# Half of a normalisation moved to ScalarE, and low parts computed later on VectorE

**Profile.** The page is one execution under the profiler, slowest core; times in us unless marked ns, Lnnn a source line. Parts: engine busy times, 40 slices in busy tenths (PEclk is TensorE's granted clock), DMA queues, the critical chain, the costliest instruction groups (busy, mean ns, idle before and its releaser), DMA issues.

```text
span 831.8 us, 13610 instructions
## 1 busy us (share of the span) xinstructions
PE 719.2 (86%) x4941; PEld 435.0 (52%) x4941; DVE 730.5 (88%) x1541; ACT 637.3 (77%) x859; POOL 64.1 (8%) x84
## 2 busy tenths in 40 slices
PE   4489979999899989899799998999798997999685
PEld 3233477336753378334773367533683346733485
DVE  2579998999899997999889988899989998899776
ACT  2579778895988768896788958888588966889374
POOL 0001001010001001010010101001010100101000
PEclk9789999999999979999999988999999998999779
DMA  8944385254643466143852547434671438414100
GB/s 264 216 100 78 70 183 130 50 95 96 165 89 64 76 153 152 39 89 74 180 126 53 96 93 168 91 63 77 142 159 42 89 67 187 103 33 94 27 0 26
DMA packets 42513, 85.29 MB, mean 103 GB/s; under 512 B 6608, under 2 KB 24016, under 8 KB 42448
## 3 DMA queue, kind: packets, MB, share of 16 engines
q1 hardware_dynamic: 31216, 46.48, 23.6%
q0 software_dynamic: 10368, 37.75, 22.2%
q10 hardware_dynamic: 864, 0.20, 0.2%
HBM read 8.92 MB, written 4.19 MB: 16 GB/s over the span
## 4 chain that ended last, share of the span: by engine, by line
PE 33%; DVE 33%; ACT 16%; issue 9%; DMA 6%; SPq 3%; ACTq 0%; DVEq 0%; POOLq 0%
ACT p_sb L451 6%; DVE p_sb L752 6%; PE ps_rest L587 6%; PE ps_u L575 6%; DVE e_sb L752 6%; PE ps L555 6%; PE ps L658 5%; PE ps_u L670 5%; ACT p_sb L445 5%; DMA acc<-u_sb 4%; DVE stats L790 4%; DVE u_sb L744 3%; SPq L264 3%; DVE z L834 2%; DVE u_sb L814 2%
## 5 line engine op out<-in xcount | busy, mean ns | idle before, releaser
L752 DVE SCALAR_TENSOR_TENSOR p_sb<-p_sb,clip_t 128x1024 f32<-128x1024 f32 x184 | 215.5, 1217 | 2.6 <-ACT p_sb L409 2.6
L409 ACT ACTIVATE p_sb<-ps 128x1024 f32<-128x1024 f32 x184 | 178.6, 1028 | 10.1 <-PE ps L555 10.1
L555 PE MATMUL ps<-q_st,k_st 128*128 128x512 f32 x512 | 164.1, 433 | 22.7 <-DMA k_st<-u_sb 9.7
L555 PEld LDWEIGHTS ps<-q_st,k_st 128*128 128x128 f32 x512 | 85.2, 191 | 131.3 <-ACT p_sb L409 77.4
L575 PE MATMUL ps_u<-p_sb,v_sb 128*32 128x512 f32 x736 | 122.4, 597 | 13.1 <-DVE acc L744 8.3
L670 PE MATMUL ps_u<-u_sb,p_sb 128*128 128x128 f32 x1024 | 128.9, 281 | 0.0
L670 PEld LDWEIGHTS ps_u<-u_sb,p_sb 128*128 128x128 f32 x1024 | 125.0, 198 | 1.2
L587 PE MATMUL ps_rest<-p_sb,ones 128*32 128x512 f32 x736 | 122.6, 598 | 0.0
L658 PE MATMUL ps<-ident,p_sb 128*128 128x128 f32 x512 | 74.1, 291 | 32.5 <-ACT p_sb L451 31.7
L445 ACT ACTIVATE p_sb<-p_sb,sd_col 128x1024 f32<-128x1024 f32 x64 | 72.9, 1140 | 33.9 <-DVE row_max L861 33.9
L752 DVE SCALAR_TENSOR_TENSOR e_sb<-e_sb,clip_t 128x1024 f32<-128x1024 f32 x72 | 85.8, 1218 | 11.0 <-ACT e_sb L409 11.0
(11 more groups left out here) (104 smaller groups left out, 824.7 us busy)
## 6 DMA issues: line engine op xcount, KB each, us to landing
acc<-u_sb POOLq DMA_DIRECT2D x40, 512.0 KB, 4.5
q_st<-u_sb SPq DMA_DIRECT2D x128, 128.0 KB, 2.4
k_st<-u_sb SPq DMA_DIRECT2D x128, 128.0 KB, 2.4
xb_sb<-rows POOLq DMA_DIRECT2D x16, 512.0 KB, 5.0
xb_sb<-x_sb POOLq DMA_DIRECT2D x16, 512.0 KB, 6.3
x_sb<-in_x SPq DMA_DIRECT2D x8, 512.0 KB, 4.2
out_dram<-u_sb SPq DMA_DIRECT2D x16, 256.0 KB, 2.3
u_sb<-in_adj SPq DMA_DIRECT2D x4, 512.0 KB, 8.1
```

Source lines behind the costliest of these rows:

```text
L409: act.activation(slot(g), ps[g % 2][:], ACT.Exp, scale=SCALE).then_inc(exp_ready, 1)
L555: mm = pe.matmul(ps[g % 2][:, s], k_st[:, h, j * P:(j + 1) * P], q_st[:, h, s], start=True, stop=True)
L752: dve.scalar_tensor_tensor(out=slot(g), in0=slot(g), scalar=LO, in1=clip_t[:, j, :], op0=ALU.max, op1=ALU.min).then_inc(probs_ready, 1)
```

**Starting point.**

| what | value |
|---|---|
| time, median of 3 runs (lowest to highest) | 836.59 us (835.28 to 836.88) |
| the profiled execution's own time / its span | 833.59 / 831.8 us |
| VectorE busy | 730.5 us (88%) |
| TensorE busy (matmuls) | 719.2 us (86%) |
| ScalarE busy | 637.3 us (77%) |
| chain that ended last | PE 33%, VectorE 33%, ScalarE 16%, issue 9%, DMA 6% |
| line 475, ScalarE 128x128 from PSUM with a column as scale | 0.37 us for one |

**Reference program.**

```python
def _layernorm(x, eps=1e-05):
    m = jnp.mean(x, -1, keepdims=True); v = jnp.var(x, -1, keepdims=True)
    return (x - m) / jnp.sqrt(v + eps)

# first layer
out = ctx @ Wo.T + bo + x
mu = mean(out); var = mean(square(out - mu))
out = (out - mu) * rsqrt(var + EPS) * gamma + beta
x = _layernorm(x + out)
# second layer
Wh = x @ W
e = leaky_relu(Wh @ a[:D] + (Wh @ a[D:]).T)
alpha = softmax(where(adj > 0, e, -inf))
x = _layernorm(x + elu(alpha @ Wh))
```

**Patch.** ScalarE normalises the last four of the eight tiles out of PSUM, with `rstd_col` as scale and a new column `shift` = -mean * rstd as bias. VectorE computes that column, normalises the first four tiles as before, and then multiplies ScalarE's four tiles by gamma and adds `x_beta`, each in one operation over 128x512. ScalarE's high part of the next batch's keys moves behind `rstd_x`. VectorE's low part of the queries moves behind `sd_col`, and the low part of the keys behind the first row maximum.

```diff
+            def high_part(i, n):
+                src, hi, done = ((ps_u, q_hi, q_ps), (ps[0], k_hi, k_ps))[n]
+                act.wait_ge(done, i + 1)
+                act.activation(hi, src[:], ACT.Identity, bias=bias_col[:, n:n + 1]).then_inc(hi_ready, 1)
...
                 rstd_of(i * 4 + 1)
+                act.wait_ge(shift_ready, i + 1)
+                act.wait_ge(rstd_ready, i * 4 + 1)
+                for t in range(NT // 2, NT):
+                    ins = act.activation(g0[:, t * P:(t + 1) * P], ps[1][:, t * P:(t + 1) * P], ACT.Identity,
+                                         bias=shift[:, t - NT // 2:t - NT // 2 + 1],
+                                         scale=rstd_col[:, t:t + 1])
+                ins.then_inc(normal, 1)
                 if not last:
-                    high_parts(i + 1)
+                    high_part(i + 1, 0)
...
                 rstd_of(i * 4 + 2, dst=rstd_x[:, :, 0])
+                if not last:
+                    high_part(i + 1, 1)
...
-                for t in range(NT):
+                low, high = HALF_TILES
+                for t in low:
+                    if t == 3:
+                        dve.wait_ge(rstd_ready, i * 4 + 1)
+                        dve.scalar_tensor_tensor(out=shift[:], in0=mean[:, NT // 2:NT], scalar=-1.0,
+                                                 in1=rstd_col[:, NT // 2:NT], op0=ALU.mult, op1=ALU.mult
+                                                 ).then_inc(shift_ready, 1)
                     ins = dve.scalar_tensor_tensor(out=tiles(g0)[:, t, :], in0=tiles(ps[1][:])[:, t, :],
                                                    scalar=mean[:, t:t + 1], in1=rows[:, 1, :],
                                                    op0=ALU.subtract, op1=ALU.mult)
                 chain(ins)
-                dve.wait_ge(rstd_ready, i * 4 + 1)
                 dve.wait_ge(xb_ready, i * 32 + 32)
-                for which in HALF_TILES:
-                    for t in which:
-                        ins = dve.scalar_tensor_tensor(out=z0[:, t, :], in0=tiles(g0)[:, t, :],
-                                                       scalar=rstd_col[:, t:t + 1],
-                                                       in1=tiles(x_beta)[:, t, :],
-                                                       op0=ALU.mult, op1=ALU.add)
-                    ins.then_inc(z0_ready, 1)
+                for t in low:
+                    ins = dve.scalar_tensor_tensor(out=z0[:, t, :], in0=tiles(g0)[:, t, :],
+                                                   scalar=rstd_col[:, t:t + 1], in1=tiles(x_beta)[:, t, :],
+                                                   op0=ALU.mult, op1=ALU.add)
+                ins.then_inc(z0_ready, 1)
+                h = slice(NT // 2, NT)
+                dve.wait_ge(normal, i + 1)
+                chain(dve.tensor_tensor(tiles(g0)[:, h, :], tiles(g0)[:, h, :],
+                                        rows[:, 1:2, :].broadcast_to([P, NT // 2, F]), ALU.mult))
+                dve.tensor_tensor(z0[:, h, :], tiles(g0)[:, h, :], tiles(x_beta)[:, h, :], ALU.add
+                                  ).then_inc(z0_ready, 1)
...
                 variance(with_mean=False)
-                if not last:
-                    low_parts(i + 1, (0,))
                 dve.wait_ge(sd_ps, i + 1)
                 dve.wait_ge(rstd_ready, i * 4 + 2)
                 dve.tensor_tensor(sd_col[:], ps[1][:, 0:2 * NT].rearrange("p (t c) -> p t c", c=2),
                                   rstd_x[:].broadcast_to([P, NT, 2]), ALU.mult).then_inc(sd_ready, 1)
                 if not last:
-                    low_parts(i + 1, (1,))
+                    low_parts(i + 1, (0,))
...
                 row_maximum(0)
                 negative(0)
+                if not last:
+                    low_parts(i + 1, (1,))
                 for t in range(NT):
                     if t + 1 < NT:
                         row_maximum(t + 1)
```

More of the change, by code:

```diff
@@ L105, in build @@
         mean = sb("mean", [P, NT])
+        shift = sb("shift", [P, NT // 2])
         f_var = sb("f_var", [P, NT])
@@ L213, in build @@
         rstd_ready = sem("rstd_ready")
+        shift_ready = sem("shift_ready")
+        normal = sem("normal")
         act_chain = sem("act_chain")
@@ L483, in _ @@
             act.wait_ge(b_loaded, 7 * 16)
-            high_parts(0)
+            high_part(0, 0)
+            high_part(0, 1)
             save_v(0, ps[1])
```

**Outcome.** The kernel now needs 0.99% less time.

The changed kernel took 826.32 us (median of 16 runs, 823.27 to 832.73) against 835.88 us (16 runs, 830.84 to 837.62). The ratio, estimated from all runs, is 0.9901, 95% interval 0.9886 to 0.9917: 8.3 us less, between 6.9 and 9.5. (The two medians lie 9.6 us apart, just beyond that interval; the text goes by the ratio.) Its profiled execution took 825.64 us, with a span of 823.8 us against 831.8.

The account below looks back on a forecast made before the run. One serial chain through VectorE, ScalarE and TensorE bounds the kernel. Columns scaled 0.6 to 0.8 us earlier, less the loss at the second maximum: net 0.3 to 0.5 us times eight batches, 2.4 to 4 us; 833.5 us, range 830.8 to 837.0.

Parts of the forecast that it names:

- The direction: Whole kernel: faster by over 0.2% at 0.58, within 0.2% at 0.28, slower by over 0.2% at 0.14.
- the chain through the normalisation and the scaled columns: Serial waits through VectorE, ScalarE and TensorE; the time the columns are scaled sets the start of the row-tile loop.
- First gain: Normalisation on VectorE: 3.7 to 3.9 against 4.35 us, so the second half of z0 is ready about 0.5 us earlier.
- Second gain: Column scaling no longer waits for the queries' low part: 0.5 us more, some taken back by ScalarE's copy of the values.
- Given back: Keys' low part, 1.28 us, between the row maxima takes most of 0.96 us slack; ScalarE waits some 0.3 us.
- part: At the second row maximum, ScalarE regains some of its 0.3 us wait, having idled there for the transposed tile anyway.

Follow-up runs that it names:

- ScalarE's tiles alone: The changed kernel with VectorE's two low parts back in their old places; ScalarE's four tiles and the later high part of the keys stay: 828.84 us, ratio 0.9916.
- the low parts alone: The kernel before with only VectorE's low parts of queries and keys moved as in the change: 833.32 us, ratio 0.9980.

**Why the prediction was wrong.**

The direction was right, and so was the place: the chain through the normalisation and the scaled columns. The size was not. The forecast was 3.1 us under before (range from 5.8 under to 0.4 over, counted from 836.59 us), and the kernel became 8.3 us faster, between 6.9 and 9.5. Two terms of the sum were mis-sized, the gain at the scaled columns and the loss at the second row maximum, and TensorE's clock had no term.

**The main cause** is that the serial chain between the first variance and the last exponential of the row tiles became 0.82 us shorter in each of seven batches, and 0.46 us in the last: 6.2 us, by the steps that don't go with the clock. 0.46 us of it is that ScalarE normalises four of eight tiles beside VectorE (6.46 to 6.00 us from variance to variance, in all eight batches). The rest is that VectorE scales the columns before it computes the low part of the queries (0.75 to 0.31 us from the start of rstd_x, in seven), less 0.08 us that the low part of the keys costs in its new place. Where added matmuls kept TensorE's clock at its upper level through the row-tile loop, one profiled execution of each kernel took, from the first statistics to the end, 6.8 us less with the change than before, and 4.0 us less with ScalarE's tiles alone.

**First gain, from half of the normalisation leaving VectorE: forecast 0.5 us, measured 0.46.** Right, and for the reason given. ScalarE's four tiles took 1.50 us and ended at 393.46, VectorE's own four ended at 393.37, and its first wide product started at 393.50: they just fitted.

**Second gain, from the columns no longer waiting for the low part of the queries: forecast 0.1 to 0.3 us (0.5, of which ScalarE's copy of the next batch's values takes back some), measured 0.44.** The step was mis-sized. The copy of the values stood ahead of rstd_x in the kernel before too (395.70 to 396.72). In the changed kernel it started at 396.16 and took 1.02 us, and the logarithm of the second variance started at 397.12, as the copy ended; from the start of that variance to the logarithm it was 0.20 us, as before. Nothing was taken back. The kernel with the high part of the keys put back ahead of that copy shows how near it stood: there the columns came 0.25 us later and the time was 828.16 us.

**Given back, as the low part of the keys now delays the second row maximum: forecast about 0.3 us per batch at the second row maximum, measured 0.03 at the second exponential and 0.08 at the last.** This step failed too, and by as much. The second maximum does come 1.2 us later after the first, and ScalarE's second leaky ReLU does start 0.27 us later after it. But ScalarE's next operation, the copy of a transposed tile, follows TensorE's transposes: in the kernel before these ended at 405.08 and the copy started at 405.12, 1.27 us after the leaky ReLU; in the changed kernel they were done at 404.70, and the copy started 1.05 us after the leaky ReLU. The exponential behind the copy came 5.52 us after the first maximum instead of 5.49. The prediction named this idle time and let it return "part"; it returned 0.24 of 0.27 us. With the low part of the keys cut to one column the second exponential came 5.49 us after the first maximum, as before, and the kernel took 826.22 us, the changed one's time within the noise.

Together: the prediction counted 0.3 to 0.5 us for each of eight batches, and the fixed steps gave 0.82 us in seven and 0.46 us in the eighth, which prepares no next batch. The chain alone, 6.2 us under 836.59 us, would have lain 0.4 us below the range.

**What the prediction put at nothing: TensorE's granted clock.** Of the measured 8.3 us, 2.1 us (0.7 to 3.3 by the interval) lie beyond the chain. The clock fell to its lower level (1.2 instead of 2.4 GHz) for a while in each batch: in six of eight batches of the kernel before within 1 us of the scaled columns, where TensorE has done sixteen 128x2 products and waits, in the seventh as the loop began, in the eighth at the first variance, and in some batches again in the loop. The loop took 19.91 us at a mean granted clock of 1.00 and 22.43 us at 0.85. In the runs with a record the mean granted clock was 0.9436 for the kernel before (18 runs) and 0.9475 for the changed one (16 runs). That fits a small extra gain, but that the change itself brings it is argued, not shown: the cause of these 2.1 us stays open. The clock may also be why the two halves, timed alone, don't split like the chain: ScalarE's tiles alone took 828.84 us (mean clock 0.952), 7.0 us less than before, and the low parts alone 833.32 us (0.947), 1.7 us less, where the chain gives 3.7 and 2.5 us.

The Trainium skill, in "TensorE: Matmul & The Clock Gate", section "What's actually happening", says that the throttled state is the default and that activity releases it. The traces agree as to activity: with bf16 matmuls added in the waits, the loop showed a granted clock of 1.00 in the fifth and seventh batch, where it had been 0.92 and 0.85, and the kernel before became 1.1% faster (827.54 us) by matmuls that compute nothing.

**What to carry to other kernels.**

When an operation moves into a stretch that the chain passes, look one operation further on each engine: if the consumer waits for something else right behind, the delay is swallowed, and only what goes beyond that wait is paid. An operation that only the next batch needs belongs behind the one that the others wait for, and then behind the next, as far as its own reader allows. Before two executions are compared in the trace, take out what the change can't touch: here the preparation (95.4 to 99.4 us in the profiled executions) and the batches in which TensorE's clock fell.

**What the runs showed of the hardware that was not expected.**

- The clock fell without a long wait. In the fourth batch of the kernel before it fell at 397.85, and TensorE's longest wait since the statistics' products was the one it stood in, 1.1 us in all, behind sixteen products of 128x2. The transposed row right behind took 1.94 us, with a mean granted clock of 0.53 from 397.7 to 400.2. In the seventh batch the same products and the same wait of 1.1 us passed at 1.00, and the row took 1.06 us; there the clock fell at 694.81, as the loop began. So neither this work nor this wait alone decides where it falls.
- A float32 product of 128x512 shows as two rows: three products took 2.74 us, about 0.9 us each, while four bf16 products of the same shape took 1.03 us together, about 0.26 us each.
- ScalarE's four tiles of 128x128 from PSUM with a scale and a bias column took 1.50 us: each lasted 0.46 us and started 0.35 us after the one before. VectorE's four of the same shape took 1.14 us (0.34 us each), so that half and half was near the balance.
